# A graph network on one core: the second aggregation's sums placed behind the third ranking, and that ranking's keys and counts made in four parts

### What does this kernel compute?

```python
# SAGE layers (L0): twice a sum over the edges' destinations
def _sage_conv(x, src, dst, W_l, W_r, b, num_nodes):
    agg = jax.ops.segment_sum(x[src], dst, num_segments=num_nodes)
    ...
    return mean @ W_l.T + x @ W_r.T + b
h = jax.nn.relu(_sage_conv(x, src, dst, W1_l, W1_r, b1, N_NODES))
out = _sage_conv(h, src, dst, W2_l, W2_r, b2, N_NODES)
...
# spline part (L1): row, col = edges; 5*5*5 kernels, 4*4*4 = 64 cells
t = h @ stn4_w + stn4_b
new_pseudo = jnp.clip(pseudo + t[col] - t[row], 0.0, 1.0)
basis2, idx2 = spline_basis(new_pseudo)
return spline_conv(x, row, col, basis2, idx2, conv_w, conv_b)
...
x = _layernorm(x + L0(x)); x = _layernorm(x + L1(x))
```

### What was edited?

The second aggregation's `sum_rows` and its copy move from ahead of the third ranking to behind it, where the last scatters of that ranking run beside them. The last 15 groups of `t` are fetched in the ranking's block. `sort_pass` takes a list of parts: for each, keys of those groups are made as soon as their `t` has landed, and they are counted at once (parts of 40, 8, 4 and 3 groups). A count uses rows of 7 spans instead of 39, in every ranking. Two more of the 55 groups of `t` are fetched before the ranking (one beside the first sums, one beside the products), and the ranking's block scatters 34 groups instead of 42. `cmf` shares the room of `cmv`.

```diff
-        def sort_pass(tag, ka16, kb16, far, C, NBK, T, NP, rowi, blk, tile_f, tile_i, pa_f, pa_i, pool_first, pool_last, keys_first,
+        def sort_pass(tag, ka16, kb16, far, C, NBK, T, NP, rowi, blk, tile_f, tile_i, pa_f, pa_i, pool_first, pool_last, parts,
...
-                cmv = sb(tag + "cmv", [P, NB, NP], fp16, c=cs)
+                cmv = sb(tag + "cmv", [P, NB, NP if first_f is None else max(NP, T)], fp16, c=cs)
-                    cmf = sb(tag + "cmf", [P, NB, T], fp16, c=cs)
...
                         for k in range(HALF):
-                            last = nc.tensor.matmul(lane(k), A[:, j, k, :], B[:, j, k, :], start=False, stop=True,
+                            last = nc.tensor.matmul(pr[a, k * NBK:(k + 1) * NBK], A[:, j, k, a], B[:, j, k, :], start=False, stop=True,
...
-                    keys_first(v)
...
                     def count(n, j):
+                        cols = bass.ds(n * HALF, HALF)
                         v.wait_ge(cused, free(n))
-                        onehots(n, j).then_inc(cmade, 1)
-
-                    with v.Fori(0, NBT // 2) as i:
-                        for h in range(2):
-                            count(i * 2 + h, h)
-                    if NBT % 2:
-                        count(NBT - 1, 0)
+                        nc.vector.tensor_tensor(A[:, j, :, a], spans2[:, None, a].to_broadcast([P, HALF, NB]),
+                                                ka16[:, cols, :].to_broadcast([P, HALF, NB]), ALU.is_equal)
+                        nc.vector.tensor_tensor(B[:, j, :, :], iota16[:, None, 0:NBK].to_broadcast([P, HALF, NBK]),
+                                                kb16[:, cols, :].to_broadcast([P, HALF, NBK]), ALU.is_equal).then_inc(cmade, 1)
+
+                    for first, end, keys_of in parts:
+                        keys_of(v)
+                        with v.Fori(first // 2, end // 2) as i:
+                            for h in range(2):
+                                count(i * 2 + h, h)
+                        if end % 2:
+                            count(end - 1, 0)
                     v.wait_ge(cused, NBT + 2)
+                    go = line.on(v)
...
                 sort_pass("sa", kaS, kbS, far, EC, NCH, TS, NPS, row_s, chunk_i, st_f, st_i, sa_f, sa_i, some_by_cell, all_by_src,
-                          source_keys, by_src, NSEND, GW)
+                          [(0, NSEND, source_keys)], by_src, NSEND, GW)
...
-        T_SENDS = [17, 18, 26, 38, TS // HALF]
-        agg = sb("agg", [XW + 1, NPAD], c=cE)
+        T_SENDS = [18, 19, 28, 40, TS // HALF]
         cF = ExitStack()
         with cF:
             tsrc = sb("tsrc", [P, TS, 9], bf16, c=cF)
             tdst = sb("tdst", [P, TS, TW], c=cF)
             t_by_dst = Fetch("td", t_tab, dst_i, tdst, TS, cF)
 
+            cG = ExitStack()
+            agg = sb("agg1", [XW + 1, NPAD], c=cG)
             cp = ExitStack()
             with cp:
                 acc = pb("g1acc", [P, NB, 512], cp)
...
+            cG.close()
+            cp = ExitStack()
+            with cp:
+                rows4 = pb("g2rows", [P, RQ, 512], cp)
+                gather_rows("g2", rows4, lambda pool: t_by_dst.on_pool(pool, T_SENDS[2], T_SENDS[3]))
+
+
+            NSEND2 = TS // HALF
+            send2 = Send("xd", rs, slice(1, 1 + CX), row2, rec_x, TS, cF)
+            X_SENDS = [34, 51, 52]
+            kaX = sb("kaX", [P, TS, 1], fp16, c=cF)
+            kbX = sb("kbX", [P, TS, 1], fp16, c=cF)
+            farX = sb("farX", [P, TS], c=cF)
+            ck = ExitStack()
+            with ck:
+                fl = sb("fl3", [P, TS, 3], c=ck)
+                kf = sb("kf", [P, TS], c=ck)
+                no_edge = sb("no_edge", [P, TS], c=ck)
+                own = sb("own", [P, 1], c=ck)
+
+                def nothing(eng):
+                    pass
+
+                def rest_of_t(pool):
+                    t_by_dst.on_pool(pool, T_SENDS[3], T_SENDS[4])
+
+                def moved_cells(first, end):
+
+                    c = slice(first * HALF, end * HALF)
+
+                    def steps(v):
+                        go = line.on(v)
+                        if first == 0:
+                            go(nc.vector.reduce_sum(fl[:, :, :], tsrc[:, :, :].rearrange("p t (a d) -> p t d a", a=3), axis=AX))
+                            go(nc.vector.tensor_copy(kf[:, :], chunk_i[:, :]))
+                            go(nc.vector.scalar_tensor_tensor(rs[:, :, 5], kf[:, :], float(P), rs[:, :, 0], ALU.mult, ALU.add))
+                            span_steps(go, no_edge[:, :], rs[:, :, 5])
+                            go(nc.vector.tensor_copy(kaX[:, :, 0], no_edge[:, :]))
+                            go(nc.vector.tensor_scalar(no_edge[:, :], rs[:, :, 0], 0.0, None, ALU.is_lt))
+                            go(nc.vector.tensor_scalar(own[:, :], pcol[:, :], float(TS), float(P * TC), ALU.mult, ALU.add))
+                            go(nc.vector.scalar_tensor_tensor(farX[:, :], iota_f[:, 0:TS], own[:, :], no_edge[:, :], ALU.add, ALU.mult))
+                        for h in range(2):
+                            v.wait_ge(t_by_dst.got[h], ((end + 1 - h) // 2) * (16 * HALF))
+                        p = tdst[:, c, :]
+                        go(nc.vector.tensor_tensor(p, rs[:, c, 2:5], p, ALU.add))
+                        go(nc.vector.tensor_tensor(p, p, fl[:, c, :], ALU.subtract))
+                        go(nc.vector.tensor_scalar(p, p, 0.0, 1.0, ALU.max, ALU.min))
+                        go(nc.vector.tensor_scalar(p, p, float(KS - 1), None, ALU.mult))
+                        cell_steps(go, p, rs[:, c, 2:5], kf[:, c])
+                        go(nc.vector.scalar_tensor_tensor(kbX[:, c, 0], no_edge[:, c], 1000.0, kf[:, c], ALU.mult, ALU.add))
+
+                    return steps
+
+                cuts = [0, 40, 48, 52, NSEND2]
+                sort_pass("sd", kaX, kbX, farX, TS, CELLS, TC, NPX, row2, cell_i, ct_f, ct_i, ca_f, ca_i, rest_of_t, nothing,
+                          [(f, e, moved_cells(f, e)) for f, e in zip(cuts, cuts[1:])], send2, X_SENDS[0], XW, first_f, first_i)
+
+
+            agg = sb("agg2", [XW + 1, NPAD], c=cF)
             cp = ExitStack()
             with cp:
                 acc = pb("g2acc", [P, NB, 512], cp)
-
-                def rest_of_t(pool):
-                    t_by_dst.on_pool(pool, T_SENDS[3], T_SENDS[4])
-                    t_by_dst.finish(pool)
-
-                gather_rows("g2", acc, lambda pool: t_by_dst.on_pool(pool, T_SENDS[2], T_SENDS[3]))
-                sum_rows("g2", acc, rest_of_t)
-
-
-                cs = ExitStack()
-                with cs:
-                    np_ = sb("np_", [P, TS, 3], c=cs)
-                    fl = sb("fl3", [P, TS, 3], c=cs)
-                    block = cs.enter_context(nc.Block())
-
-                    @block.vector
-                    def _(v):
-                        go = line.on(v)
-                        p = np_[:, :, :]
-                        go(nc.vector.memset(agg[:, NN:NPAD], 0.0))
-                        go(nc.vector.tensor_copy(agg[:, 0:NN].rearrange("p (a b) -> p a b", a=NB), acc[0:XW + 1, :, 0:CH]))
-                        go(nc.vector.reduce_sum(fl[:, :, :], tsrc[:, :, :].rearrange("p t (a d) -> p t d a", a=3), axis=AX))
-                        go(nc.vector.tensor_tensor(p, rs[:, :, 2:5], tdst[:, :, 0:3], ALU.add))
-                        go(nc.vector.tensor_tensor(p, p, fl[:, :, :], ALU.subtract))
-                        go(nc.vector.tensor_scalar(rs[:, :, 2:5], p, 0.0, 1.0, ALU.max, ALU.min))
-
-
-        cs = ExitStack()
-        with cs:
-            send2 = Send("xd", rs, slice(1, 1 + CX), row2, rec_x, TS, cs)
-            NSEND2 = TS // HALF
-            SORT_SENDS = 42
-            kaX = sb("kaX", [P, TS, 1], fp16, c=cs)
-            kbX = sb("kbX", [P, TS, 1], fp16, c=cs)
-            farX = sb("farX", [P, TS], c=cs)
-
-            def nothing(eng):
-                pass
-
-            ck = ExitStack()
-            with ck:
-                pX = sb("pX", [P, TS, 3], c=ck)
-                flX = sb("flX", [P, TS, 3], c=ck)
-                kf = sb("kf", [P, TS], c=ck)
-                sf = sb("sf", [P, TS], c=ck)
-                own = sb("own", [P, 1], c=ck)
-                block = ck.enter_context(nc.Block())
-
-                @block.vector
-                def _(v):
-                    go = line.on(v)
-                    go(nc.vector.tensor_copy(kf[:, :], chunk_i[:, :]))
-                    go(nc.vector.scalar_tensor_tensor(rs[:, :, 5], kf[:, :], float(P), rs[:, :, 0], ALU.mult, ALU.add))
-                    span_steps(go, sf[:, :], rs[:, :, 5])
-                    go(nc.vector.tensor_copy(kaX[:, :, 0], sf[:, :]))
-                    go(nc.vector.tensor_scalar(pX[:, :, :], rs[:, :, 2:5], float(KS - 1), None, ALU.mult))
-                    cell_steps(go, pX[:, :, :], flX[:, :, :], kf[:, :])
-                    go(nc.vector.tensor_copy(rs[:, :, 2:5], flX[:, :, :]))
```

(19 more changed lines are left out.)

### Where does the old version spend its time?

How to read it: one execution, slowest core, us unless ns; L and a number is a source line. 1 busy time by engine, 2 the same in 40 slices (tenths; PEclk the granted TensorE clock), 3 DMA queues, 4 the chain that set the end, 5 groups by cost and what they waited for, 6 DMA issues and landing times. The chain is left out here.

```text
span 4714.0 us, 56440 instructions
## 1 busy us (share of the span) xinstructions
PE 2285.9 (48%) x13322; PEld 1680.0 (36%) x13323; DVE 2460.0 (52%) x5705; ACT 517.1 (11%) x1175; POOL 3065.4 (65%) x3124
## 2 busy tenths in 40 slices
PE   0155300361056666444444764664555006888875
PEld 0144200251034444343443432443443005666643
DVE  8877400482067777311113972698777004555557
ACT  2122100000001111000000003100221001222210
POOL 0677777776677777577773767761777667777720
PEclk9999999995578888655555975795555555555568
DMA  1000000000142222522221003100000011011130
GB/s 39 1 2 2 3 2 14 1 2 14 17 69 52 50 52 50 50 51 53 51 52 12 1 5 86 39 1 0 2 2 2 6 21 21 13 13 13 12 4 4
DMA packets 175821, 104.37 MB, mean 22 GB/s; under 512 B 130037, under 2 KB 137973, under 8 KB 175477
## 3 DMA queue, kind: packets, MB, share of 16 engines
q0 software_dynamic: 99584, 42.14, 8.8%
q1 hardware_dynamic: 69589, 60.21, 5.0%
q10 hardware_dynamic: 6592, 1.44, 0.2%
HBM read 79.23 MB, written 24.33 MB: 22 GB/s over the span
## 5 line engine op out<-in xcount | busy, mean ns | idle before, releaser
L187 POOL DMA_INDIRECT rec_c<-recC,row_c x416 | 448.8, 1079 | 285.5 <-DVEq L332 128.7
L187 POOL DMA_INDIRECT rec_x<-rs,row x440 | 435.3, 989 | 266.0 <-issue 135.8
L2061 POOL DMA_INDIRECT c3u<-x_tab,cdst x480 | 469.4, 978 | 176.9 <-issue 142.5
L1249 POOL DMA_INDIRECT c2u<-h_tab,cdst x480 | 461.3, 961 | 184.0 <-issue 143.4
L209 POOL DMA_INDIRECT tdst<-t_tab,dst_i x440 | 421.3, 958 | 232.1 <-issue 124.6
L1387 POOL DMA_INDIRECT m2g<-msg,posc_i x440 | 419.1, 952 | 170.4 <-issue 136.6
L187 POOL DMA_INDIRECT rec_s<-recS,row_s x416 | 407.5, 980 | 131.0 <-issue 131.0
L1451 PE MATMUL acc<-m2g,m2oh 128*128 128x64 f32 x880 | 201.9, 424 | 327.0 <-DMA m2g<-msg,posc_i 327.0
L1290 PE MATMUL c2z<-w2s,c2ut 128*128 x960 | 313.1, 485 | 20.8 <-issue 20.2
L1451 PEld LDWEIGHTS acc<-m2g,m2oh 128*128 128x128 f32 x880 | 191.9, 331 | 338.5 <-issue 338.5
L1408 DVE TENSOR_TENSOR m2oh<-m2nodes,rs 128x1024 f32<-128x1024 f32 x55 | 67.3, 1223 | 453.0 <-PE acc L1451 453.0
(11 more groups left out here) (532 smaller groups left out, 4774.2 us busy)
## 6 DMA issues: line engine op xcount, KB each, us to landing
msg<-c2m SPq DMA_DIRECT2D x60, 256.0 KB, 2.3
m2slr<-rows_d SPq DMA_DIRECT2D x55, 256.0 KB, 3.4
g2slr<-rows_d SPq DMA_DIRECT2D x55, 256.0 KB, 3.4
c2u<-h_tab,cdst POOLq DMA_INDIRECT x480, 2.5
c3u<-x_tab,cdst POOLq DMA_INDIRECT x480, 2.4
m2g<-msg,posc_i POOLq DMA_INDIRECT x440, 2.5
tdst<-t_tab,dst_i POOLq DMA_INDIRECT x440
rec_x<-rs,row POOLq DMA_INDIRECT x440, 2.1
```

The source lines that it names most:

```text
L187: nc.gpsimd.indirect_dma_start(out=self.table, out_offset=bass.IndirectOffsetOnAxis(ap=self.rowi[:, k:k + 1], axis=0), in_=self.recs[:, k, ...
L1249: nc.gpsimd.indirect_dma_start(out=u[:, n % 2 * HALF + k, :], out_offset=None, in_=table, in_offset=bass.IndirectOffsetOnAxis(ap=rows[:, n ...
L2061: nc.gpsimd.indirect_dma_start(out=u[:, n % 2 * HALF + k, :], out_offset=None, in_=x1_tab, in_offset=bass.IndirectOffsetOnAxis(ap=cdst[:, ...
```

### What were the times without the change?

| what | us |
|---|---|
| median of three runs | 4706.01 |
| the profiled execution: its time, its span | 4715.68, 4714.0 |
| busy: GpSimd (POOL), VectorE (DVE), TensorE (PE) | 3065.4, 2460.0, 2285.9 |
| one indirect DMA on GpSimd: busy, idle before the next | 0.95 to 0.97, 0.30 |
| second sums beside t's fetch, 3010 to 3160: PE, DVE, POOL busy of 150; granted clock | 106.6, 140.6, 112.5; 1.00 |
| third ranking, 3260 to 3700: PE, DVE, POOL busy of 440; granted clock | 223.1, 303.6, 316.2; 0.50 |
| products of the first layer, 2760 to 2845: PE, DVE, POOL busy of 85; granted clock | 47.0, 45.5, 61.1; 0.54 |
| GpSimd's idle time between the third ranking's block and the last one | 10.2 |
| one turn of the third ranking | 6.5 |
| last record's scatter starts, next stage's first instruction | 3864.9, 3876.0 |

### What happened to the run time?

Faster: a run takes 1.7% less time than it did.

The changed kernel takes 4627.53 us (median of four runs, 4626.38 to 4629.57), against 4707.58 us for the kernel before in the same comparison (four runs, 4705.84 to 4709.22). The ratio is 0.983, with a 95% interval of 0.9815 to 0.9846: faster by 80 us. The profiled executions have spans of 4625.2 and 4714.0 us, 88.8 us apart. That is 9 us more than the medians give, mostly because the profiled execution of the kernel before took 4715.68 us, 8.1 us over its median.

The account below looks back on a forecast made before the run. GpSimd was taken to set the pace. First record at about 3185 instead of 3284 us (-99), plus 26 given back, made -73 us, less a little for more blocks and loops: 4636 us, between 4616 and 4666.

Parts of the forecast that it names:

- GpSimd's idle time ahead of the first record: Between last t column and first record: 119.8 us idle falls to about 32 us, so some 88 us go.
- The t columns beside the counts: Third ranking's block: 15 groups of t run beside keys and counts, at 0.95 us and 0.30 us of issue a column.
- Narrower counts in the first ranking: First ranking: counts by 7 spans shorten its counts, but GpSimd does not idle there; no gain was counted.
- The price of the two t groups taken forward: Before the ranking: one group joins the products, 10 us more there; the other fits beside the first sums.
- What was given back: First record to next stage: GpSimd waits for the ranking, then barrier, sums and three groups; 617 us against 592, plus 26 us.
- The way to slower: Second sums at half clock, 177 to 233 us, and late t or slower DMAs, 25 us: 4717 us; slower had chance 0.02.

Follow-up runs that it names:

- four further runs: Kernel before with 7-span counts alone, 4699.27 us; changed kernel with keys and counts in one part, 4679.65; with one-input third-ranking counts, 4630.37; with 36 record groups, 4634.85.

### Why was the prediction right, and where its terms were off?

The prediction was 4636 us, from 4616 to 4666; measured were 4627.53 us. The forecast of a gain of about 70 us came out at 80, by the mechanism that it named, with four terms mis-sized that partly cancel. Between the first t column and the next stage, where the order of the work changed, the profiled executions differ by 72.1 us, and the forecast had 73. That this agrees so closely is luck: up to the first record the change won 83.5 us and not 99, and behind it gave back 11.4 us and not 26.

**The main cause: GpSimd's idle time ahead of the first record.** The prediction said that this engine sets the pace, that 119.8 us of its idle time would shrink to about 32, and that the rest of the ranking's start would hide behind the last 15 groups of t. The trace after has 30.0 us. With keys and counts in one part after the last t, everything else as in the changed kernel, the idle time was 82.8 us and the kernel was only 33 us faster than before instead of 80. So the parts are worth some 47 us, more than half, with about 5 us of doubt. Counts by 7 spans alone, in the kernel before, gave 13.4 us. Taken from the 33 us, some 20 us are left for the new order of sums and t, with the groups dealt out anew; that is worked out, since the order was not run alone. The three pieces are not independent: with the parts in place, 52 of the 55 counts of the third ranking are hidden, and narrower ones cannot win there what they won without them.

**The t columns beside the counts were not free (14 us longer, 10 of them by the counts).** The prediction let the last 15 groups run beside the keys and counts at their usual pace, about 151 us for 120 columns. They took 164.9 us, mainly because while VectorE counts, GpSimd's DMA instruction takes 1.30 us instead of 0.95. The counts put together from instructions with one SBUF tensor input took it back to 0.95, with VectorE busy without a pause, and the last column came 7.8 us earlier; with no counts beside them, the columns took 155.1 us. Even this is 4 us over the 151: a pause of 2.7 us instead of 0.3 stands after the 113th DMA of the block, and beside the key steps at its start single DMAs took up to 1.6 us. The length of the VectorE instruction alone does not do it: beside a reduction of 4.28 us with one SBUF input the DMAs stayed at 0.95. The Trainium skill, page "SBUF — State Buffer", section "Who interferes with whom", states that a VectorE instruction with two SBUF inputs contends with a GpSimd instruction that reads SBUF, and one with at most one SBUF input outside the two-port modes does not. The trace agrees on the first kind, 1.30 us instead of 0.95; the DMA takes its row numbers from the SBUF tile `dst_i`. The one-input counts left the DMAs at 0.95 us, but no trace here shows whether they ran outside the two-port modes.

**Narrower counts in the first ranking were not worth nothing.** The prediction left the narrower counts of the earlier ranking by source at zero because GpSimd does not idle there. Its DMAs were being held up all the same: their mean beside those counts fell from 1086 to 1025 ns when, in the kernel before, the counts alone were narrowed, and 2.8 us were won by the end of GpSimd's 201st DMA, some 411 us into the kernel. Idle time does not show an engine that is busy for longer. The profiled execution of the changed kernel is 10.8 us ahead at the first t column; 2.8 us of that are borne out by this effect. The four further runs, all of which count by 7 spans, start their first t column between 2573.5 and 2575.4 us, 4 to 6 us ahead, so a part of the rest is variation between executions, and where the remainder comes from stays open.

**The price of the two t groups taken forward (13.9 instead of 10 us).** The forecast was that one more group costs 10 us beside the products and that the other fits beside the first sums. The products' block did grow by 10.9 us. The first sums with 18 instead of 17 groups grew by 3.3 us to GpSimd's next column behind them (2762.2 - 2579.3 = 182.9 us, and 2754.6 - 2568.5 = 186.2 us), since GpSimd now ends that block last.

**What was given back (11.4 instead of 26 us).** For the stretch from the first record to the next stage, 592 us before, the prediction had the ranking outlast its 34 groups, then a change of block of 10 us, sums and copy of 195 us, and a last block of 31 us with 10 us behind it, 617 us in all; measured were 603.1. Ranking (370.6 us) and sums (195.3 us) came out as forecast. The two changes of block were taken too dear. VectorE's last step of the ranking ends at 3561.0 and TensorE's first of the sums starts at 3562.1 us, since the engine that ends last there is VectorE and no longer GpSimd. And behind the last block, with 24 DMAs instead of 104, the next stage starts 3.6 us after GpSimd's last record instead of 10.1. With two more groups of records in the ranking's block, 36 instead of 34, GpSimd ended it last again: 6.3 us passed between blocks, and GpSimd's first column beside the sums came 8.9 us later.

**The way to slower did not come.** It needed second sums at half clock; they ran at a granted clock of 0.97, that is at 2.4 GHz, behind a ranking at 0.50, and in 195.3 us with their copy.

Of the 88.8 us between the two profiled spans, 72.1 lie where the order of the work changed, 10.8 ahead of it and 5.9 behind it. The last stage took 838.0 us before and 832.1 after, and between 832.9 and 835.6 in the four further runs (835.1 in the one that has the old order), so no effect of the change on it is shown. Some 9 of these 16.7 us are no gain at all, since the spans differ by that much more than the medians; of the rest, only the 2.8 us of the narrower counts are shown.

### What carries over to other kernels?

Where one engine's transfers set the pace, look for the longest idle gap of that engine and ask which part of the work in it needs only the data that has already landed: making keys and counts in parts as the data came took the gap from 82.8 to 30.0 us. Then price what runs beside the transfers: VectorE's counts, with two SBUF tensor inputs an instruction, stretched each of GpSimd's DMA instructions beside them from 0.95 to 1.30 us, which no idle time shows, only the mean duration. When work is dealt out to blocks, count which engine ends each block last, because a block that GpSimd ended last cost 2.5 to 10 us before the next one started, the more the more DMAs it had behind its last pause, and the ranking's block that VectorE ended last cost 1.1 us.

### What did the runs show of the hardware that was not expected?

- GpSimd's indirect DMA instruction and VectorE's two-input instruction fall into step: 1.30 us busy and 0.30 us idle, 1.60 us a column, two counts of 0.8 us. Beside the wide counts of the ranking by source, 0.70 us each, it was 1.10 us busy and 0.30 us idle, again two counts. Beside one-input instructions of 0.13 to 0.14 us each, and beside a one-input reduction of 4.28 us, it stayed at 0.95 us. The counts were not slowed: two of them took 1.61 us also where no DMA ran beside them. Beside the key steps with two fp32 inputs of 1.16 us, some DMAs took 0.95 us and some 1.6 us.
- The pause between GpSimd's last DMA of a block and its first of the next, where GpSimd ended last, grew with the number of DMAs in short blocks: 2.5 to 2.8 us after 8, 6.3 us after 64, 6.9 us after 72, and 8.9 us after 96. Within long blocks a pause of 1.5 to 2.8 us stands after the first 113 DMAs and then after every 112. The block of 288 DMAs in which 63 came after the last such pause ended with 6.3 us, as the block of 64 did; that of 144, with 31 after it, with 3.7 us; and the old ranking's block of 336, with 111 after it, with 10.2 us. The pause thus seems to go by the DMAs since the last such gap; what causes it was not tried.
